# Count matrices by plain scatters of multiplicities instead of scatter-adds of one

### What is the reference?

```python
norm = dinv[row] * dinv[col]
for l in range(5):
    edge_fea = concat([edge_attr[:, 3:] @ ew1[l], edge_attr[:, 0:3] @ ew2[l]])
    msg = norm[:, None] * (h[row] + edge_fea)
    agg = segment_sum(msg, col, num_segments=n)
    h = relu(concat([h, agg]) @ mlp_w[l] + mlp_b[l])
    h = batchnorm(h)          # relu too, except after the last layer
```

### Which lines change?

The scatter no longer adds. For each edge VectorE counts how many edges to the same cell come in earlier rounds, among the 20 of its own partition and those of the partition before and the two after (four lags); one more than that count (`times`) is written, so that the last write to a cell leaves its number of edges. The windows now start 20 edges earlier so that the partition before is seen, and the cells of all 80 edges in view are masked. The rounds in the three blocks become 7, 3 and 10.

```diff
-    ROUNDS = (8, 13, WIN)
+    ROUNDS = (7, 10, WIN)
...
+        times = sets[:, 3 * SET + 2 * NTR * WIN:3 * SET + 2 * NTR * WIN + NTR * WIN // 2].bitcast(BF16)\
+            .rearrange("p (i j) -> p i j", j=WIN)
...
-        valid = feat_t[:, 0, NP - 2 * WS - NTR * WIN:NP - 2 * WS].rearrange("p (i j) -> p i j", j=WIN)
-        assert 4 * WS <= NP and ROOM_W // 2 + 1 <= NP - 2 * WS - NTR * WIN and 3 * NTR * WIN <= 1024
+        valid = feat_t[:, 0, NP - WS:NP].rearrange("p (i j) -> p i j", j=LOOK)
+        here = slice(WIN, 2 * WIN)
+        PAIRS = NTR * LAGS * WIN * (WIN - 1) // 2
+        assert 4 * WS <= NP and ROOM_W // 2 + 1 <= NP - 2 * WS and 3 * NTR * WIN <= 1024 and PAIRS // 2 <= NP and LAGS == 4
+
+        def equal_of(j):
+            a = NTR * LAGS * j * (j - 1) // 2
+            return feat_t[:, 1, :].bitcast(BF16)[:, a:a + NTR * LAGS * j].rearrange("p (i n) -> p i n", i=NTR)
         trash = sb("trash", [P, 1])
-        one = sb("one", [P, 1], BF16)
...
-                pool.indirect_dma_start(dense, bass.IndirectOffsetOnAxis(ap=scatter_at[:, i, j:j + 1], axis=0), one[:], None,
-                                        element_offset=i * ROOM, compute_op=ALU.add).then_inc(scattered[i // 4], 16)
+                pool.indirect_dma_start(dense, bass.IndirectOffsetOnAxis(ap=scatter_at[:, i, j:j + 1], axis=0), times[:, i, j:j + 1], None,
+                                        element_offset=i * ROOM).then_inc(scattered[i // 4], 16)
...
-                sp.wait_ge(zeros_ready, 3)
+                sp.wait_ge(zeros_ready, 2)
...
-                link(dve.tensor_scalar(starts, triples(first_z, 2), float(WIN_MAX), None, ALU.min))
+                link(dve.tensor_scalar(starts, triples(first_z, 2), float(WIN_MAX), 1.0, ALU.min, ALU.max))
                 dve.tensor_scalar(starts_i[:], starts, float(P), None, ALU.mult).then_inc(starts_ready, 1)
                 link(dve.tensor_tensor(fits[:], triples(last_c, 2), starts, ALU.subtract))
-                dve.tensor_scalar(fits[:], fits[:], float(WIN), None, ALU.is_lt)
+                link(dve.tensor_scalar(fits[:], fits[:], float(WIN), None, ALU.is_lt))
+                dve.scalar_tensor_tensor(fits[:], triples(first_z, 2), 1.0, fits[:], ALU.is_ge, ALU.mult)
...
                 link(dve.scalar_tensor_tensor(cell, src_lo, float(NT * P), off_w, ALU.mult, ALU.add))
-                dve.tensor_scalar(valid, off_w[:, :, 0:WIN], 0.0, None, ALU.is_ge)
                 link(dve.scalar_tensor_tensor(cell, src_hi, float(P), cell, ALU.mult, ALU.add))
-                link(dve.scalar_tensor_tensor(valid, off_w[:, :, 0:WIN], float(P), valid, ALU.is_lt, ALU.mult))
-                link(dve.tensor_tensor(clash, cell[:, :, 0:WIN], cell[:, :, WIN:2 * WIN], ALU.is_equal))
-                link(dve.tensor_tensor(same, cell[:, :, 0:WIN], cell[:, :, 2 * WIN:3 * WIN], ALU.is_equal))
+                link(dve.tensor_scalar(valid, off_w, 0.0, None, ALU.is_ge))
+                link(dve.scalar_tensor_tensor(valid, off_w, float(P), valid, ALU.is_lt, ALU.mult))
+                link(dve.scalar_tensor_tensor(cell, cell, trash[:], valid, ALU.subtract, ALU.mult))
+                link(dve.tensor_scalar(cell, cell, trash[:], None, ALU.add))
+                link(dve.tensor_tensor(clash, cell[:, :, here], cell[:, :, 2 * WIN:3 * WIN], ALU.is_equal))
+                link(dve.tensor_tensor(same, dst_w[:, :, here], dst_w[:, :, 3 * WIN:4 * WIN], ALU.is_equal))
                 link(dve.tensor_tensor(clash, clash, same, ALU.add))
-                link(dve.tensor_tensor(same, dst_w[:, :, 0:WIN], dst_w[:, :, 3 * WIN:4 * WIN], ALU.is_equal))
-                link(dve.tensor_tensor(clash, clash, same, ALU.add))
-                link(dve.tensor_tensor(clash, clash, valid, ALU.mult))
-                link(dve.tensor_tensor(same, dst_w[:, :, 0:WIN], dst_w[:, :, 1:WIN + 1], ALU.is_gt))
+                link(dve.tensor_tensor(clash, clash, valid[:, :, here], ALU.mult))
+                link(dve.tensor_tensor(same, dst_w[:, :, here], dst_w[:, :, WIN + 1:2 * WIN + 1], ALU.is_gt))
                 link(dve.tensor_tensor(clash, clash, same, ALU.add))
                 link(dve.tensor_reduce(clashes[:], clash, AX_X, ALU.add))
                 dve.tensor_copy(clashes_b[:], clashes[:]).then_inc(clash_ready, 1)
+                for j in range(1, WIN):
+                    last = dve.tensor_tensor(equal_of(j).rearrange("p i (d j) -> p i d j", j=j),
+                                             cell[:, :, :].rearrange("p i (d j) -> p i d j", j=WIN)[:, :, :, 0:j],
+                                             cell[:, :, WIN + j:WIN + j + 1].unsqueeze(3).to_broadcast([P, NTR, LAGS, j]),
+                                             ALU.is_equal)
+                link(last)
+                dve.memset(same[:, :, 0], 0.0)
+                for j in range(1, WIN):
+                    last = dve.tensor_reduce(same[:, :, j], equal_of(j), AX_X, ALU.add)
+                link(last)
+                link(dve.tensor_scalar(times, same, 1.0, None, ALU.add))
                 dve.wait_ge(clash_summed, 1)
                 link(dve.tensor_scalar(light[:], bank[:, 5, 0:NTR], 0.5, None, ALU.is_lt))
                 link(dve.tensor_tensor(light[:], light[:], fits[:], ALU.mult))
-                link(dve.tensor_tensor(valid, valid, light[:].unsqueeze(2).to_broadcast([P, NTR, WIN]), ALU.mult))
-                link(dve.scalar_tensor_tensor(same, cell[:, :, 0:WIN], trash[:], valid, ALU.subtract, ALU.mult))
+                link(dve.scalar_tensor_tensor(same, cell[:, :, here], trash[:],
+                                              light[:].unsqueeze(2).to_broadcast([P, NTR, WIN]), ALU.subtract, ALU.mult))
                 dve.tensor_scalar(scatter_at, same, trash[:], None, ALU.add).then_inc(scatter_ready, 1)
...
-                    at = act.value_load(starts_i[0:1, i:i + 1], min_val=0, max_val=WIN_MAX * P)
+                    at = act.value_load(starts_i[0:1, i:i + 1], min_val=P, max_val=WIN_MAX * P)
                     for flat, into in ((dst, dst_w), (src, src_w)):
-                        from_here = flat[ds(at, (P - 1) * WIN + LOOK)]
+                        from_here = flat[ds(at - WIN, (P - 1) * WIN + LOOK)]
```

More of the change, by code:

```diff
@@ L415, in _ @@
                 pool.iota(trash[:], [[0, 1]], CELLS, 1, **imp).then_inc(consts, 1)
-                pool.memset(one[:], 1.0).then_inc(zeros_ready, 1)
                 pool.memset(ones_col[:], 1.0).then_inc(zeros_ready, 1)
@@ L601, in _ @@
                     turn_edges(pe, i)
-                pe.wait_ge(zeros_ready, 3)
+                pe.wait_ge(zeros_ready, 2)
                 pe.wait_ge(clash_ready, 1)
```

### Where does the old version spend its time?

How to read it: one execution, slowest core, us unless ns; L and a number is a source line. 1 busy time by engine, 2 the same in 40 slices (tenths; PEclk the granted TensorE clock), 3 DMA queues, 4 the chain that set the end, 5 groups by cost and what they waited for, 6 DMA issues and landing times. The chain is left out here.

```text
span 7678.0 us, 117344 instructions
## 1 busy us (share of the span) xinstructions
PE 5313.9 (69%) x25939; PEld 3194.1 (42%) x26234; DVE 2407.9 (31%) x7290; ACT 896.8 (12%) x2431; POOL 3668.2 (48%) x3615
## 2 busy tenths in 40 slices
PE   1204576776577775677775777775777777999997
PEld 1103333334233333333333333333333335788876
DVE  6538333334222223222223322223222243100012
ACT  2310000002000002000002000002000012222221
POOL 3888555554555554555554555545555532300003
PEclk9965788887788887888886888886888878999998
DMA  5352444444544444444444444444444543111112
GB/s 188 2 67 2 138 133 133 133 132 117 149 136 140 138 137 139 140 137 140 140 139 131 145 138 142 137 120 146 142 137 142 147 140 129 52 56 57 57 44 85
DMA packets 461801, 907.26 MB, mean 118 GB/s; under 512 B 157441, under 2 KB 284190, under 8 KB 449134
## 3 DMA queue, kind: packets, MB, share of 16 engines
q0 software_dynamic: 250192, 627.20, 31.0%
q1 hardware_dynamic: 157630, 147.03, 6.1%
q10 hardware_dynamic: 53856, 131.73, 5.5%
HBM read 779.74 MB, written 125.94 MB: 118 GB/s over the span
## 5 line engine op out<-in xcount | busy, mean ns | idle before, releaser
L1060 POOL DMA_INDIRECT sets<-rows,index x2960 | 2799.2, 946 | 2384.4 <-ACT index L1089 1504.4
L1516 PE MATMUL bank<-sets,row_out 128*128 x3206 | 1362.0, 450 | 662.5 <-issue 399.8
L1565 PE MATMUL bank<-resid,arena 128*128 128x512 bf16 x3700 | 1356.9, 405 | 241.5 <-issue 241.3
L1243 DVE TENSOR_SCALAR row_out<-arena,neg_base 128x128 bf16 x2640 | 760.4, 331 | 1952.7 <-issue 1605.0
L1517 PE MATMUL bank<-sets,row_out 128*128 x3280 | 1033.6, 315 | 279.5 <-issue 154.5
L1567 PE MATMUL bank<-sets,arena 128*128 128x256 bf16 x3920 | 1129.7, 288 | 64.8 <-issue 54.5
L1516 PEld LDWEIGHTS bank<-sets,row_out 128*128 x3280 | 363.8, 111 | 1300.4 <-issue 1095.1
L1565 PEld LDWEIGHTS bank<-resid,arena 128*128 128x128 bf16 x3920 | 402.6, 103 | 842.8 <-issue 476.7
L2045 PE MATMUL bank<-sets,arena 128*128 128x256 f32 x2480 | 659.2, 393 | 85.5 <-ACT arena L2061 40.8
L1089 ACT ACTIVATE index<-arena x740 | 152.2, 206 | 4671.9 <-remote 2510.3
L376 POOL DMA_INDIRECT dense<-one,sets x320 | 542.0, 1694 | 198.3 <-issue 96.7
(11 more groups left out here) (333 smaller groups left out, 4526.1 us busy)
## 6 DMA issues: line engine op xcount, KB each, us to landing
arena<-dense ACTq DMA_DIRECT2D x80, 1184.0 KB
sets<-rows,index POOLq DMA_INDIRECT x2960
arena<-dense ACTq DMA_DIRECT2D x81, 384.0 KB
rows<-resid SPq DMA_DIRECT2D x56, 512.0 KB, 3.0
expert_out<-arena SPq DMA_DIRECT2D x109, 256.0 KB, 2.2
dense<-feat_t SPq DMA_DIRECT2D x16, 1568.2 KB, 45.6
rows<-sets SPq DMA_DIRECT2D x56, 256.0 KB, 3.4
arena<-expert_in SPq DMA_DIRECT2D x54, 256.0 KB, 2.7
```

Source lines behind the costliest of these rows:

```text
L1060: pool.indirect_dma_start(got0_words[:, j, 0:W0 // 2] if first else got[:, j, :], None, rows0 if first else rows, bass.IndirectOffsetOnAxi ...
L1243: ins = dve.tensor_scalar(tile(hot, at + j), iota_bf, dst_col[:, ds(c + j, 1)], base, ALU.subtract, ALU.is_equal)
L1516: pe.matmul(to, ones, rows_here[:, ds(from_here + j * wide, 2 * D)], start=start, stop=False)
L1565: pe.matmul(bank[:, 5, 0:2 * D], dense_in_sb[:, u * P:(u + 1) * P], high_parts[:, u, :], start=u == 0, stop=False)
```

### What were the times without the change?

| what | value |
|---|---|
| time, median of 3 runs (lowest to highest) | 7662.81 us (7650.24 to 7694.97) |
| profiled execution: its own time, its span | 7680.4 us, 7678.0 us |
| busy PE, DVE, ACT, POOL over the span | 5313.9, 2407.9, 896.8, 3668.2 us |
| POOL busy, of 175 us from 114 to 289 us | 148.88 us; DVE 172.33 us |
| POOL busy, of 82 us from 289 to 371 us | 66.56 us; PE, DVE, ACT 0 us |
| POOL busy, of 85 us from 452 to 537 us | 65.77 us; DVE 1.00 us |
| POOL busy, of 228 us from 537 to 765 us | 192.97 us; DVE 179.46 us |

### What did the forecast say?

GpSimd's scatters were taken to bound the first two blocks, scatters and VectorE together the third. Savings of 46 and 74 us and nothing in the third sum to 120 us, layers unchanged: 7545 us, between 7505 and 7600 us.

### What happened to the run time?

Change in run time: +2.7%.

| what | before | after |
|---|---|---|
| time, median of 8 runs (lowest to highest) | 7661.54 us (7645.17 to 7694.97) | 7870.49 us (7855.36 to 7878.68) |
| profiled execution: its own time, its span | 7680.4 us, 7678.0 us | 7869.32 us, 7866.9 us |
| first block, start to next block | 371 us | 452 us |
| second block | 160 us | 79 us |
| third block, start to first layer | 237 us | 425 us |

The ratio of after to before is 1.0268, with a 95% interval of 1.025 to 1.0286: the change makes the kernel slower by 209 us. In the two profiled executions the first layer starts at 768.5 and at 956.7 us, 188 us later, and the spans differ by 189 us; so in these two the whole loss lies ahead of the layers. The next lines are starts from the timelines (start us, us, instruction [idle before <-releaser]): after's second block, third block and first layer, then before's first layer.

What follows compares the result with a forecast made beforehand.

Steps and rivals of the forecast that it cites:

- The price of a scatter: All three blocks: a plain scatter takes 1.3 us with the gap to the next, a scatter-add 2.0 us.
- VectorE's added work: Ahead of the first block's scatters: 29 us for comparisons and sums, 4 us for masking; scatters start at 147 us.
- Scatters of the first block done by about 300 us: First block: 112 plain scatters take about 147 us, starting at 147 instead of 114 us.
- VectorE ends the first block near 322 us: First block: VectorE ends near 322 instead of 288.5 us; the second block starts near 325 us, 46 us saved.
- The second block takes its own 80 us and a few more: Second block: its own 80 us plus a few for stores and the meeting; 74 us saved.
- The third keeps its 234 us, however cheap a scatter is: Third block: scatters and VectorE end together before the change, so it gives nothing.
- The way to the slower side: All blocks: two-byte elements set the price, scatters stay at 2.0 us, about 7700 us; slower by over 0.5% had chance 0.05.
- the first two steps of the sum: 46 us saved by the second block's start near 325 us, then 74 us saved in the second block.

Runs made afterwards that it cites:

- short pause: The changed kernel with a 128x128 memset on GpSimd behind each plain scatter; 7560.93 us, ratio 1.0067 to the kernel before.
- middle pause: The changed kernel with a 128x300 memset on GpSimd behind each plain scatter; 7651.49 us, ratio 0.9964 to the kernel before.

### Why was the prediction wrong?

The main cause of the measured outcome: GpSimd issued plain scatters every 1.26 us without a pause, and while it does so the other engines hardly get on. Many of ScalarE's and SyncE's register instructions took 0.7 us, where ScalarE's had taken 46 ns. The signals (semaphore steps) that VectorE waits for in the first block came 15 to 49 us after the end of TensorE's matmuls as the profile models it, where they had come after 14 ns. VectorE did 24.56 us of work in the 148 us of the first block's scatters and 7.82 us in 210 us of the third's. The first layer started 188 us later: the first block took 81 us longer (31 of them VectorE's added work ahead of the scatters), the second 80 us less, the third 187 us more.

Each of the following runs was compared with the kernel before on the same chip. With the addition put back the loss was 27 us, where the change cost 209 us; with the plain scatter as the only edit to the kernel before, it was 146 us; with gathers, which write nothing to DRAM, at the same pace it was 198 us; with plain scatters spaced to one every 1.83 us it was 38 us.

- **The price of a scatter: right.** The forecast took 1.0 us and 0.3 us to the next from a plain scatter elsewhere in the kernel, against 1.7 and 0.3 us with the addition. Measured: 0.996 and 0.30 us.
- **VectorE's added work: right.** 33 us were forecast ahead of the first scatter; it started at 144.9 instead of 114.3 us, 31 us later.
- **Scatters of the first block done by about 300 us: right.** They were done at 290 us.
- **VectorE ends the first block near 322 us: wrong, and this is the step that failed.** The next block started at 452 us. The forecast let VectorE, ScalarE and TensorE keep their own pace beside faster scatters, and asked only which side ends last. They stood almost still until the scatters were out, kept from work by slowed instructions and late signals, and then did the block's work: from 293 to 452 us VectorE was busy for 148.91 of 159 us.
- **The second block takes its own 80 us and a few more: right.** It took 79 us. There are 48 scatters in it, VectorE's operations stretch part of them, and they come every 1.44 us on average.
- **The third keeps its 234 us, however cheap a scatter is: wrong for the same reason.** It took 425 us. For 200 us scatters came every 1.26 us and VectorE did next to nothing: it stood 110 us for edge windows whose DMAs ScalarE issued late, and twice 44 us more; its work followed.
- **The way to the slower side** was given as the price hanging on two-byte elements, with 0.05 for slower. The price did fall; the kernel got slower in a way that the prediction did not name, and the chance was too small for that.

The sum of the forecast was 46 + 74 + 0 = 120 us gained. Where the stall is kept away the first two steps of the sum hold: with a short pause behind each scatter the second and third block started at 327.6 and 409.3 us, where the forecast had 325 and 410. For the third block no run shows the forecast's 234 us with faster scatters: with a middle pause (one scatter every 1.50 us) it took 302 us. The first layer still started 45 us earlier there than in the kernel before, and the ratio was 0.9964 (0.9939 to 0.9988).

A plain scatter takes 0.96 us alone and up to 1.88 us beside VectorE in the first block. The Trainium skill, page "SBUF — State Buffer", section "Who interferes with whom", says of SBUF's ports that only the pair that VectorE and GpSimd share is contended, and that it is an exclusive lock. The slower scatters fit that. The same section of the Trainium skill gives ScalarE no part in that pair. What cost the time here is something else than this lock: ScalarE, too, was slowed to an instruction in 0.7 or 1.4 us, on register instructions that name no tile.

The trace of before could have told it. Its scatter-adds never came faster than one in 1.84 us, and there not one of 1310 register instructions was over 300 ns; but in its layers GpSimd issues gathers every 1.25 us, and with seven of them in 8 us, 0.42 of the other engines' register instructions were over 300 ns. The forecast took the price of a plain scatter from a later stretch, and did not look at what the other engines did beside fast indirect DMAs. Open stays what the engines share there: the records show stretched instructions and late signals, not the unit that makes them wait. Nor do the runs tell the issue of a DMA from its completion, since both came at the same pace in each of them.

### What carries over to other kernels?

A cheaper GpSimd DMA is not free for the others: a long run of indirect DMAs every 1.26 us all but stopped the other engines here. Every 1.50 us they still made one block 65 us longer; every 1.83 us they stretched nothing, but then there was no gain either. So pace them, or put long runs where the other engines have nothing to do. Before a slow producer is made faster, look in the trace for a stretch where it already runs at the new pace, and read there what all the other engines do. Here short instructions at steady distances with "issue" ahead of them were a slowed instruction stream, and long waits with "remote" were late signals of an engine that had already gone on.

### What did the runs show of the hardware?

- Whether the others are slowed goes by the pace of the indirect DMAs, not by their kind: scatters and gathers every 1.25 to 1.27 us stretched 74 to 77 of the 112 or 113 register instructions in the third block; scatters every 1.35 us 30, every 1.50 us 2, every 1.83 or 1.85 us none. It does not go by how busy GpSimd is: in the first block it was busy for 0.85 of the time with scatter-adds every 1.85 us or more, and for 0.77 with plain scatters.
- It seems to feed itself: VectorE's operations slow GpSimd (with the middle pause a scatter of 0.97 us took 3.33 us at times beside a 2.82 us operation), which keeps the pace low; once VectorE stands, GpSimd runs at full pace and VectorE stays standing. With the short pause the first two blocks were free of it (a scatter every 1.55 and 1.59 us) and the third was caught by it (every 1.35 us), with the same code.
- A signal of TensorE can be late by far more than an instruction is stretched: by 15 to 49 us in the first block with plain scatters, against 14 ns with scatter-adds, by the modelled ends of the matmuls. None of TensorE's 17 register instructions there took over 300 ns.
- The transfers themselves were not held up. In the first block the last packet of a plain scatter came 0.8 us after GpSimd had issued it, from the first scatter to the last.
- Plain scatters need fewer packets: the trace of after has 461801 - 425961 = 35840 packets less, 112 for each of the 320 scatters. The 128 two-byte packets of a scatter-add became 16 of 16 bytes.
